# U += D by an accumulating DMA from GpSimd, and edge products of both ends of u merged

**Profile.** One profiled execution on the slowest core, in us unless ns is written; L12 is line 12 of the kernel. 1 busy time (PEld: TensorE's weight loads), 2 busy tenths in 40 slices (PEclk: granted clock), 3 DMA queues, 4 the chain that ended last, 5 costly groups with the idle time before them and its releaser, 6 DMA issues.

```text
span 682.1 us, 13345 instructions
## 1 busy us (share of the span) xinstructions
PE 635.0 (93%) x4145; PEld 490.4 (72%) x4145; DVE 588.7 (86%) x790; ACT 551.2 (81%) x1005; POOL 593.8 (87%) x588
## 2 busy tenths in 40 slices
PE   2168999999999999999999999999999999999994
PEld 2026777777887777777888777877887777877782
DVE  4948599989999999998899889998898989998875
ACT  4446787888898888888889888888889888888864
POOL 1526899999999999999999999999999999999961
PEclk9979999999999999999999999999999999999998
DMA  7885314332333323332234323333233332333122
GB/s 313 247 251 188 131 48 139 140 129 89 123 139 139 125 94 135 139 139 94 107 137 139 139 92 123 139 139 111 99 128 139 139 114 102 138 139 137 23 121 92
DMA packets 29153, 90.28 MB, mean 132 GB/s; under 512 B 7721, under 2 KB 8272, under 8 KB 24400
## 3 DMA queue, kind: packets, MB, share of 16 engines
q1 hardware_dynamic: 28848, 89.55, 37.3%
q10 hardware_dynamic: 288, 0.52, 0.4%
HBM read 51.74 MB, written 38.31 MB: 132 GB/s over the span
## 4 chain that ended last, share of the span: by engine, by line
PE 83%; DVE 4%; POOL 4%; SPq 3%; DMA 3%; ACT 2%; issue 1%; DVEq 0%; ACTq 0%; POOLq 0%
PE x_ps L540 43%; PE x_ps L588 15%; PE y_ps L578 14%; PE y_ps L580 7%; PE x_ps L561 2%; DMA comb_dram<-staged 2%; DMA c_yp<-in_L_cond_B_grid_dram 1%; PE y_ps L514 1%; POOL C L323 1%; SPq L193 1%; SPq L196 1%; POOL c_c L278 1%; DVE Z L733 1%; POOL Yp L328 1%; DVE U L738 1%
## 5 line engine op out<-in xcount | busy, mean ns | idle before, releaser
L323 POOL TENSOR_TENSOR C<-f,W 128x1024 f32<-128x1024 f32 x64 | 152.0, 2375 | 0.0
L328 POOL TENSOR_TENSOR Yp<-u,c_yp 128x1024 f32<-128x1024 f32 x64 | 152.0, 2375 | 0.0
L475 ACT ACTIVATE xbT<-xT,comb 128x512 f32<-128x512 f32 x124 | 82.2, 710 | 61.5 <-PE y_ps L580 61.4
L578 PE MATMUL y_ps<-comb,hT 128*128 128x512 f32 x256 | 131.1, 594 | 0.8 <-ACT hT L478 0.8
L786 DVE SCALAR_TENSOR_TENSOR g<-y_ps,rstd,beta 128x512 f32<-128x512 f32 x128 | 90.2, 747 | 44.5 <-POOL rstd L335 44.1
L588 PE MATMUL x_ps<-xT,downT 128*128 128x512 f32 x256 | 115.2, 593 | 0.7 <-ACT xT L456 0.7
L580 PEld LDWEIGHTS y_ps<-wide,xbT 128*128 128x128 f32 x512 | 64.2, 140 | 67.4 <-issue 67.4
L321 POOL TENSOR_TENSOR U<-U,D 128x512 f32<-128x512 f32 x64 | 81.7, 1277 | 19.0 <-DVE U L738 19.0
L456 ACT ACTIVATE xT<-x_ps 128x512 f32<-128x512 f32 x128 | 76.7, 600 | 26.0 <-PE x_ps L540 25.9
L772 DVE SCALAR_TENSOR_TENSOR y_ps<-y_ps,neg_mean,gamma 128x512 f32<-128x512 f32 x128 | 90.2, 750 | 4.3 <-ACT spent L436 4.3
L733 DVE TENSOR_TENSOR Z<-u_ps,c_z 128x1024 f32<-128x1024 f32 x64 | 78.0, 1219 | 13.6 <-ACT u_ps L380 10.9
(11 more groups left out here) (101 smaller groups left out, 1283.3 us busy)
## 6 DMA issues: line engine op xcount, KB each, us to landing
f<-in_x_dram SPq DMA_DIRECT2D x32, 1024.0 KB, 4.8
out_dram<-g SPq DMA_DIRECT2D x64, 512.0 KB, 2.8
comb<-comb_dram SPq DMA_DIRECT2D x32, 258.0 KB, 2.6
comb_dram<-staged SPq DMA_DIRECT2D x18, 258.0 KB, 2.8
c_xp<-in_L_cond_B_grid_dram SPq DMA_DIRECT2D x1, 1024.0 KB, 4.9
c_xm<-in_L_cond_A_grid_dram SPq DMA_DIRECT2D x1, 1024.0 KB, 6.9
c_yp<-in_L_cond_B_grid_dram SPq DMA_DIRECT2D x1, 1024.0 KB, 8.9
c_ym<-in_L_cond_A_grid_dram SPq DMA_DIRECT2D x1, 1024.0 KB, 11.0
```

Of the source, the lines that this page charges most:

```text
L323: pool.tensor_tensor(out=C[:, h, :, :], in0=f[:, k, :, J], in1=W[:, :, :], op=ALU.mult).then_inc(s["c_done"], 1)
L328: pool.tensor_tensor(out=Yp[:, h, :, 0:n], in0=u[:, k, :, lo:lo + n], in1=c_yp[:, :, lo:lo + n], op=ALU.mult).then_inc(s["y_done"], 1)
L475: act.activation(xbT[:, c, :], xT[:, c, :], ACT.Identity, bias=comb[:, k, DD + c:DD + c + 1]).then_inc(s["xb_ready"], 1)
L578: pe.matmul(y_ps[t][:, :], hT[:, t * P:t * P + P], comb[:, k, 0:DD], start=True, stop=False, skip_group_check=True)
```

**Timings so far.**

| what | value |
|---|---|
| median of 3 runs | 683.38 us |
| profiled execution, own time | 683.92 us |
| its span in the profile | 682.1 us |
| busy over the span: PE / DVE / ACT / POOL | 93% / 86% / 81% / 87% |
| one batch (304.80 to 323.90 us), busy PE / DVE / ACT / POOL | 19.10 / 17.39 / 16.48 / 18.38 of 19.10 us |
| granted TensorE clock in that batch | 1.00 of full speed |
| the 16 DMA engines in that batch | 33% busy, 119 GB/s |
| DVE waiting for POOL's rstd, whole span | 44.1 us in 61 waits |
| POOL's U += D waiting for DVE's U, whole span | 19.0 us in 64 waits |
| POOL's small edge products, yg_part and de_part | 64 each, 225 and 211 ns |
| one DMA issue by SP (f, in that batch) | 0.36 us |

**Task.**

```python
# L0: stencil on x (32, 512, 512), one batch at a time; f = x[b]
Af, Bf = A_grid[None] * f[:, None], B_grid[None] * f[:, None]
gradv_Af  = _grad(Af[:, 0], 1) + _grad(Af[:, 1], 2)
gradvv_Bf = _grad2(Bf[:, 0], 1) + _grad2(Bf[:, 1], 2) + _grad(_grad(Bf[:, 2], 2), 1) + _grad(_grad(Bf[:, 2], 1), 2)
df = -gradv_Af + gradvv_Bf * 0.5
x  = jnp.maximum(f + df * dt[:, None, None], 0.0)
# _grad, _grad2: central differences, with one-sided formulas of 3 and 4 points at index 0 and -1

# L1: adapter with a chosen expert, then layer norm
hidden = gelu(x @ down_W.T + down_b)                       # (32, 512, 128), exact gelu
hidden = hidden @ expert_W[id].T + expert_b[id] + domain_emb[id]   # (hidden itself where id is out of range)
x      = hidden @ up_W.T + up_b + x
out    = (x - mean) * rsqrt(var + 1e-5) * ln_gamma + ln_beta
```

**Modification.** GpSimd no longer adds D to U with its own arithmetic. It issues one DMA for each half that adds all of D[h] to U[h] in SBUF (128 partitions x 4 KB), and TensorE's eight matmuls of D a batch go; TensorE adds U later in each block, after C and the ghosts, behind a wait for the DMA. The products of edge columns (`yg_part`, `de_part`) of both ends of u are made by one operation each at h = 0, the reduce of `de_part` moves ahead of U on VectorE, and `yg_part` and Ym's first column move behind D on GpSimd. c_dedge is padded from 3 to 4 columns.

```diff
--- before.py
+++ after.py
@@ -57,7 +57,7 @@
 
         c_xp, c_xm, c_yp, c_ym, c_c, c_z = (sb(n, [P, T, DD]) for n in ("c_xp", "c_xm", "c_yp", "c_ym", "c_c", "c_z"))
         c_yghost = sb("c_yghost", [P, 2, T, 4])
-        c_dedge = sb("c_dedge", [P, 2, T, 3])
+        c_dedge = sb("c_dedge", [P, 2, T, 4])
         wide = sb("wide", [P, P + 4])
         ident, shift_up, shift_down = wide[:, 2:P + 2], wide[:, 3:P + 3], wide[:, 1:P + 1]
         dts = sb("dts", [P, 2])
@@ -80,7 +80,7 @@
         D = sb("D", [P, 2, T, H])
         W = sb("W", [P, T, H])
         yg_part = sb("yg_part", [P, 2, T, 4])
-        de_part = sb("de_part", [P, 2, T, 3])
+        de_part = sb("de_part", [P, 2, T, 4])
         xT = sb("xT", [P, CB, S])
         xbT = sb("xbT", [P, CB, S])
         hT = sb("hT", [A, S])
@@ -118,11 +118,12 @@
         names = ("ends_zeroed w_ready c_done expert_in small_in gamma_ready ids_in border_in vecs_in zeroed seeded wide_ready down_in up_in "
                  "half_ready sum_ready c_ready z_ready coef_ready edge_ready weights_t weights_ready vec_sum vec_t vec_ready bias_ps bias_ready "
                  "comb_ps_ready comb_sb_ready border_step ghosts_ready idx_step rows_ready "
-                 "picks_ready u_ready u_ps_ready z_done zcol_done d_done ym_done xp_done edge_parts edges_done xm_done uv_done y_done "
+                 "picks_ready u_ready u_ps_ready z_done zcol_done d_done ym_done xp_done pads_zeroed de_ready yg_ready ycol_done edge_done ghost_done xm_done uv_done y_done "
                  "x_ready x_taken xb_ready h_ready hid_ready y_ready mean_done squares_done g_done ve_done rstd_ready out_ready")
         s = {n: sem(n) for n in names.split()}
         grid_in = {n: sem(f"grid_in_{n}") for n in ("A0", "B0", "A1", "B1", "B2")}
         f_in = [sem(f"f_in{k}") for k in range(2)]
+        u_added = [sem(f"u_added{h}") for h in range(2)]
         comb_in = [sem(f"comb_in{k}") for k in range(2)]
 
         comb_stored = [sem(f"comb_stored{k}") for k in range(R)]
@@ -289,24 +290,23 @@
 
                     pool.wait_ge(s["x_ready"], (b - 1) * CB + (2 * h + 2))
 
-                e4, e3 = (slice(0, 4), slice(0, 3)) if h == 0 else (slice(DD - 4, DD), slice(DD - 3, DD))
-                if known(b):
-
-                    pool.wait_ge(s["edges_done"], (b - 1) * 2 + (h + 1))
-                elif h == 0:
-                    pool.wait_ge(s["edge_ready"], EDGE_OPS)
-                    pool.wait_ge(s["z_ready"], 1)
-                pool.tensor_tensor(out=yg_part[:, h, :, :], in0=u[:, k, :, e4], in1=c_yghost[:, h, :, :], op=ALU.mult)
+
+                ends = u[:, k, :, :].rearrange("p t (a q) -> p a t q", q=4)[:, 0:DD // 4:DD // 4 - 1, :, :]
                 if h == 0:
                     if known(b):
 
+                        pool.wait_ge(s["edge_done"], b * 2)
+                    else:
+                        pool.wait_ge(s["edge_ready"], EDGE_OPS)
+                        pool.wait_ge(s["pads_zeroed"], 2)
+                        pool.wait_ge(s["z_ready"], 1)
+                    pool.tensor_tensor(out=de_part[:, :, :, :], in0=ends, in1=c_dedge[:, :, :, :], op=ALU.mult).then_inc(s["de_ready"], 1)
+                if h == 0:
+                    if known(b):
+
                         pool.wait_ge(s["d_done"], b * 2)
 
                     pool.tensor_tensor(out=Z[:, :, H:H + 1], in0=u[:, k, :, H:H + 1], in1=c_z[:, :, H:H + 1], op=ALU.mult).then_inc(s["zcol_done"], 1)
-                else:
-
-                    pool.tensor_tensor(out=Ym[:, h, :, 0:1], in0=u[:, k, :, H - 1:H], in1=c_ym[:, :, H - 1:H], op=ALU.mult)
-                pool.tensor_tensor(out=de_part[:, h, :, :], in0=u[:, k, :, e3], in1=c_dedge[:, h, :, :], op=ALU.mult).then_inc(s["edge_parts"], 1)
 
                 pool.wait_ge(s["z_done"], n + 1)
                 if h == 0:
@@ -314,11 +314,20 @@
                     pool.tensor_tensor(out=D[:, h, :, 1:H], in0=Z[:, :, 2:H + 1], in1=Z[:, :, 0:H - 1], op=ALU.subtract).then_inc(s["d_done"], 1)
                 else:
                     pool.tensor_tensor(out=D[:, h, :, 0:H - 1], in0=Z[:, :, H + 1:DD], in1=Z[:, :, H - 1:DD - 2], op=ALU.subtract).then_inc(s["d_done"], 1)
-
-                inner = slice(P, H) if h == 0 else slice(0, P)
+                if h == 0 and known(b):
+
+                    pool.wait_ge(s["ghost_done"], b * 2)
+
                 pool.wait_ge(s["xp_done"], n + 1)
                 pool.wait_ge(s["d_done"], n + 1)
-                pool.tensor_tensor(out=U[:, h, :, inner], in0=U[:, h, :, inner], in1=D[:, h, :, inner], op=ALU.add)
+                pool.wait_ge(s["edge_done"], n + 1)
+                if h == 0:
+                    pool.tensor_tensor(out=yg_part[:, :, :, :], in0=ends, in1=c_yghost[:, :, :, :], op=ALU.mult).then_inc(s["yg_ready"], 1)
+                else:
+
+                    pool.tensor_tensor(out=Ym[:, h, :, 0:1], in0=u[:, k, :, H - 1:H], in1=c_ym[:, :, H - 1:H], op=ALU.mult).then_inc(s["ycol_done"], 1)
+                pool.dma_start(U[:, h, :, :].rearrange("p t j -> p (t j)"), D[:, h, :, :].rearrange("p t j -> p (t j)"),
+                               accum_op=ALU.add).then_inc(u_added[h], 16)
                 pool.wait_ge(s["w_ready"], n + 1)
                 pool.tensor_tensor(out=C[:, h, :, :], in0=f[:, k, :, J], in1=W[:, :, :], op=ALU.mult).then_inc(s["c_done"], 1)
                 q = pair_of(b, k, h, 4)
@@ -527,6 +536,8 @@
                 n = b * 2 + h
 
                 pe.wait_ge(s["uv_done"], n + 1)
+                if h:
+                    pe.wait_ge(s["ycol_done"], b + 1)
                 for c in (2 * h, 2 * h + 1):
                     if c >= 2:
 
@@ -542,16 +553,10 @@
 
                     for t in range(T):
                         add(Ym[:, h, t, loc], t, start=(t == 0))
-                    if c in (0, 3):
-                        for t in range(T):
-                            add(D[:, h, t, loc], (t - 1) % T, shift_up if t == 0 else ident)
                     for t in range(T):
                         add(V[:, h, t, loc], (t + 1) % T, shift_down if t == T - 1 else ident)
                     if c % 2 == 0:
                         pe.wait_ge(s["c_done"], n + 1)
-
-                    for t in range(T):
-                        add(U[:, h, t, loc], (t - 1) % T, shift_up if t == 0 else ident)
                     for t in range(T):
                         add(C[:, h, t, loc], t)
                     if isinstance(b, int) and b == 0 and c == 0:
@@ -559,6 +564,11 @@
 
                     pick = picks[:, :].rearrange("p (s b) -> p b s", b=NB)[:, bass.ds(b, 1), :].rearrange("p a s -> p (a s)")
                     pe.matmul(bank[:, 0:S:S - 1], ghosts[:, cols], pick, start=False, stop=False, skip_group_check=True)
+                    if c % 2 == 0:
+
+                        pe.wait_ge(u_added[h], (b + 1) * 16)
+                    for t in range(T):
+                        add(U[:, h, t, loc], (t - 1) % T, shift_up if t == 0 else ident)
                     if c % 2 == 0:
                         pe.wait_ge(s["y_done"], n + 1)
                     for t in range(T):
@@ -664,13 +674,15 @@
             dve.wait_ge(s["edge_ready"], n_edge)
             grids(c_yp, c_ym, halfY, 1)
 
+            dve.memset(c_dedge[:, 0, :, 3:4], 0.0).then_inc(s["pads_zeroed"], 1)
+            dve.memset(c_dedge[:, 1, :, 0:1], 0.0).then_inc(s["pads_zeroed"], 1)
             dve.wait_ge(s["z_ready"], 1)
             for side in range(2):
                 for j in range(3):
                     r = j if side == 0 else 2 - j
                     col = j if side == 0 else DD - 3 + j
                     sign = 1.0 if side == 0 else -1.0
-                    dve.tensor_scalar(c_dedge[:, side, :, j], c_z[:, :, col], sign * EDGE[r], None, ALU.mult).then_inc(s["edge_ready"], 1)
+                    dve.tensor_scalar(c_dedge[:, side, :, j + side], c_z[:, :, col], sign * EDGE[r], None, ALU.mult).then_inc(s["edge_ready"], 1)
                     n_edge += 1
             assert n_edge == EDGE_OPS
             dve.wait_ge(s["edge_ready"], EDGE_OPS)
@@ -732,18 +744,19 @@
                 dve.wait_ge(s["u_ps_ready"], n + 1)
                 dve.tensor_tensor(out=Z[:, :, J], in0=u_ps[:, :, :], in1=c_z[:, :, J], op=ALU.mult).then_inc(s["z_done"], 1)
                 dve.tensor_tensor(out=Ym[:, h, :, 1:H], in0=u_ps[:, :, 0:H - 1], in1=c_ym[:, :, H * h:H * h + H - 1], op=ALU.mult).then_inc(s["ym_done"], 1)
+                ghost, edge = (Ym[:, h, :, 0:1], D[:, h, :, 0:1]) if h == 0 else (Yp[:, h, :, H - 1:H], D[:, h, :, H - 1:H])
+                dve.wait_ge(s["de_ready"], b + 1)
+                dve.tensor_reduce(edge, de_part[:, h, :, :], AX.X, ALU.add).then_inc(s["edge_done"], 1)
                 if isinstance(b, int) and n == 0:
 
                     dve.wait_ge(s["ends_zeroed"], 32)
                 dve.tensor_tensor(out=U[:, h, :, :], in0=u_ps[:, :, :], in1=c_xp[:, :, J], op=ALU.mult).then_inc(s["xp_done"], 1)
                 dve.wait_ge(s["ym_done"], n + 1)
```

(8 more changed lines are left out.)

**Outcome.** Change in run time: +0.93%.

The changed kernel takes 690.07 us (median of 5 runs, 687.54 to 692.62) against 683.53 us (5 runs, 682.99 to 684.27) before: a ratio of 1.0093, 95% interval 1.0061 to 1.0125. It is slower by 0.9%; the forecast was 688 us.

A forecast was written before the change was run, and what follows sets the result against it. The loop of GpSimd and VectorE was taken to bound, 18.9 of the batch's 19.10 us. The issue adds 64 x (1.05 - 0.95) = 6 us, TensorE's 28 us become waiting: 688 us, range 661 to 717.

The forecast's parts named there:

- 28 us of TensorE's work: TensorE, eight transposing matmuls dropped: 0.44 us a group of four, 0.88 us a batch, 28 us over 32; paid only if the loop shrinks.
- the kernel before was bound by the loop: GpSimd's rstd through VectorE's Z, Ym, U to GpSimd's U+=D, C, rstd: closes without a gap, TensorE moves in step.
- 2 x 9.45 = 18.9: Loop of GpSimd and VectorE: 9.45 us from rstd to rstd, twice a batch, 18.9 of the batch's 19.10 us.
- TensorE's saving would turn into waiting: TensorE: with the loop longer by 64 x (1.05 - 0.95) = 6 us, the work saved becomes waiting.
- The forecast's way to a gain: GpSimd's issue holds it only 0.5 us, the loop loses 0.45 us a half, TensorE's 28 us come through: 655 us; faster 0.38.
- the transfer would land in time: DMA before TensorE's U, 5 us after the issue: 0.5 MB should just fit; landing later costs up to 1 us a half.
- The price of the issue: GpSimd's software DMA issue inside the loop, between the small product and C: 0.7 to 1.5 us, likeliest 1.05.
- The break-even of 0.95 us: GpSimd's issue X: VectorE's U ends at 307.8, then a 0.2 us product; C, before at 308.95, begins at 308.0 + X.
- 64 x 0.10 = 6 us: Loop, all halves: issue of 1.05 us less break-even of 0.95 us, 64 times, adds 6 us.

**Why the prediction was right, and where its terms were off.**

**The main cause.** One loop of two engines sets a batch: GpSimd's rstd, VectorE's last step of the layer norm, its Z, Ym and U, then GpSimd's U+=D (or the DMA issue), C and the next rstd. The change took TensorE's work down by 0.88 us a batch, but the loop came out no shorter: 19.20 us a batch in the mean, where the kernel before ran at 19.11. In the loop two things nearly cancelled. Issuing a DMA of 512 KB costs GpSimd 0.97 us a half where its own add cost 1.24 us. But the products yg_part and Ym's first column, and a reduce on VectorE, now lie between the steps of the loop; before, GpSimd made the products ahead of D, with idle time behind, and VectorE the reduce behind its U. With the merged and moved products (and TensorE's U behind C) but no DMA, the kernel took 695.5 us against 683.1 us; with the DMA as well, 690.1 us; with the DMA but yg_part back in idle time, 683.5 us, no different from before. So the net loss is the places of the small products, yg_part's above all. The reason that nothing was gained from 28 us of TensorE's work is the loop: with the same 512 KB a half issued by SyncE, as a copy that leaves the sum out, the kernel took 659.5 us.

**That the kernel before was bound by the loop, not by TensorE's work: right.** TensorE was busy for the whole batch with no wait of note, yet leaving out its eight matmuls of D a batch in the kernel before gave only 5.7 of 28 us (677.6 us), at 18.91 us a batch. The forecast had the loop at 2 x 9.45 = 18.9. The 0.16 us on top (9.61 for 9.45 at h = 0) came from TensorE by way of ScalarE's u_ps, 5 us over 32 batches. In the profiled executions 3.4 of the 6.0 us saved lie in 27 steady batches and 1.7 in the start.

**That TensorE's saving would turn into waiting: right.** It waits 26.0 us for GpSimd's Yp. The forecast's way to a gain, that a cheap issue would let TensorE's saving through, was sound as a mechanism: with no issue on GpSimd the loop no longer bound, and a batch took 18.10 us (652.1 us without any DMA).

**That the transfer would land in time: right.** It lands 4.8 us after the issue (median) and TensorE waited 1.5 us for it in the whole run, although the DMA engines went from 33% to 64% busy. A second issue for the same bytes cost 57.3 us of span, a copy of the same bytes issued by SyncE nothing in the steady batches.

**The price of the issue, put at 1.05 us: a little too high.** It is 0.97 us by the timeline and 0.90 us for each added issue.

**The break-even of 0.95 us (the issue would pay below it), used for both halves: wrong at h = 0.** It counted 0.15 us for the reduce ahead of U and 0.2 us for one small product, from a half h = 1. The reduce costs 0.07 us (Ym to U 1.20 us in place of 1.13). At h = 1 the small product costs 0.14 us from start to start; sum 0.07 + 0.14 + 0.97 - 1.24 = -0.06 us, and the half did get shorter (9.41 for 9.45). At h = 0 it is the product of both ends, 0.25 us, and a gap of 0.18 before the issue, 0.44 us from start to start: 0.07 + 0.44 + 0.97 - 1.24 = +0.24 us, of which 0.14 us showed (9.75 for 9.61), since the half before had a wait for ScalarE's u_ps that is gone. The forecast was 64 x 0.10 = 6 us, 0.20 us a batch; measured were 0.09 us a batch. That it met the 6.5 us between the medians was partly luck: of the 4.5 us between the profiled spans the steady batches hold 2.4, the start 1.5, which the forecast left out.

**The start.** The loads of border rows are issued by SyncE while the first U+=D is under way (GpSimd issues it at 31.75 us), and VectorE's work on them starts at 45.25 us in place of 43.23. Two of SyncE's issues took 1.40 and 1.30 us, where most of this kind ahead of them take 0.42. SyncE's queue in the changed kernel:

```profile
33.09 0.42 SPq L194 DMA_DIRECT2D xT<-in_x_dram  x1
33.56 1.40 SPq L195 DMA_DIRECT2D dt<-in_condB_dt_dram  x1
35.00 1.30 SPq L197 DMA_DIRECT2D xT<-in_L_cond_A_grid_dram  x1
```

The kernels with the moved product (1.12 and 1.25 us) and with two issues (1.08 us) show it at the same place, and the ones with no DMA from GpSimd have 0.42 us there. But a single longer issue stands at an earlier place in kernels without such a DMA too (0.63 us in the kernel before, 0.91 us in the same kernel less TensorE's matmuls of D), so that the first U+=D holds SyncE up is likely and not shown.

**What stays open.** The profiled execution of the changed kernel (688.45 us) is its second fastest of five; the slowest took 692.62 us, and no trace shows what those had more. The gap of 0.18 us between yg_part and the issue has no cause in the trace; with a product of 128 x 2 elements in its place 0.12 us of it stayed, and at h = 1 there is none.

**What to carry to other kernels.**

An engine that is busy all the time is not yet the one that bounds: look for the loop of releases that closes with no gap, and count only what shortens it (here 5.7 of 28 us). A DMA issued by GpSimd cost GpSimd 0.90 to 0.97 us of its own queue, with 256 KB as with 512 KB, so it is worth little in place of an operation of 1.2 us. Issued by SyncE the transfer cost the steady batches nothing, but that was a copy; no run shows a sum made without GpSimd. And merging small operations pays only if the merged one still lies in idle time; one of 0.25 us behind the last wait of the loop, with the gap of 0.18 us behind it, undid the rest.

**What the runs showed of the hardware.**

- The row of a GpSimd-issued DMA is not its cost: the row is 0.93 us, the next operation starts 0.65 us after it, and the other 0.3 us come back in the rows behind (C 2.70 for 2.37 us, var_eps 0.50 for 0.20 us). The Trainium skill (Perfetto Trace Analysis, DMA Instruction, SWDGE) says that two of GpSimd's eight cores, 0 and 1, write the descriptors, and (GPSIMD Engine Reference, 2.1 Instruction dispatch) that each core starts the next instruction as soon as it has done its share of the one before. By these the six others would start C early and the two would lag. The early start and the longer rows agree with that; the trace has no rows by core to show it.
- Each added issue cost the loop 0.90 us, whatever the transfer's latency. The Trainium skill (DMA: Bandwidth & Descriptors, Anatomy of one DMA) calls descriptor generation small and variable within the latency of one transfer. No run here shows that share of the latency; in GpSimd's queue the cost was not small.
- Adding in a DMA issued by GpSimd took the DMA engines about twice as long as copying in one issued by SyncE, with 9216 packets for each; no run parts the adding from the kind of queue. The 33.56 MB added took 26.7% of 16 engines over 686.6 us, 183 us; in the kernel with the copy the hardware queue grew from 36.2% of 686.6 us to 50.8% of 657.8 us, 86 us for the same bytes. A half's add lands in 4.8 us, its copy in 2.9 us:

```profile
q1 hardware_dynamic: 28848, 89.55, 36.2%
q0 software_dynamic: 9216, 33.56, 26.7%
```

```profile
q1 hardware_dynamic: 38064, 123.11, 50.8%
```

The first two rows are queues of the changed kernel, the last is of the one with SyncE's copy: packets, MB, share of 16 engines' span.
